# Attention logits of a graph network with edges on partitions, the gathered rows added by VectorE in PSUM instead of a TensorE product with the identity

## The chip, the cores and the metric

One NeuronCore of a Trainium2 chip. The metric is device time in microseconds (us) of one execution; the median of several runs is compared. TensorE (PE), VectorE (DVE), ScalarE (ACT), GpSimd (POOL) and SyncE (SP) run their own instruction streams in program order and meet only at semaphores. DMAs are issued here by SP, ACT and POOL. All numbers are float32 unless said otherwise.

## The reference, cut to what matters

The whole is a chain of four graph layers over 6250 nodes and 106250 edges, the edges sorted by their target. The change touches only the first, a GATv2 network of two attention layers (8 heads of 16 channels, then 1 head of 64), and of each layer only the logits:

```
xl = (x @ Wl + bl).reshape(N, heads, out_ch)
xr = (x @ Wr + br).reshape(N, heads, out_ch)
e = jax.nn.leaky_relu(xl[src] + xr[dst], NEG_SLOPE)
logits = jnp.einsum('ehc,hc->eh', e, att)
m = jax.ops.segment_max(logits, dst, num_segments=N)
```

For every edge, a row of xl (by its source) and a row of xr (by its target) are added, bent by a leaky relu with slope 0.2, multiplied by the vector att, and summed over the channels of each head.

## The kernel before

**Tiles and groups.** Sorted edges are cut into 880 tiles of 128 edges (P = 128), so that all edges of a tile have their target in one block of 128 nodes. GT = 4 tiles make a group; there are 220 groups (GROUPS). The width of a row is W = H * C: 128 in the first layer, 64 in the second. gat_logits runs once a layer, so there are two logit stages in the kernel, the first from about 170 to 1331 us, the second from about 2010 to 3165 us. All stages are separated by barriers over all engines.

**The pipeline.** pipeline (L119) writes the whole order out: in step t it issues each piece of the list at L2052 for group t - late, in the order of the list. A piece holds instructions for one engine, with its waits. So an engine's stream is: step by step, in each step its own pieces in the order of the list. An engine that waits in a piece also holds back all its later pieces. RING is 4, DEEP is 12.

**What one group goes through before.** POOL gathers 4 x 128 rows of xl from DRAM by indirect DMA into one of 12 slots of R (gather_rows, L1121), which come free when the slot is stored to `kept` (semaphore kept). SP fetches `locals`, the place of each edge's target in its block, spread over all partitions (fetch_locals, L1887). DVE compares them with the partition number to a one-hot matrix OHT, node by edge (turned_hots, L1894). ACT copies the block's rows of xr (copy_blocks, L1902). PE then makes the sum transposed, channels on partitions and 512 edges in the free direction, by two products per tile into PSUM: xr rows times one-hot (L1915) and the gathered rows times the identity (L1916). ACT writes 0.2 times that sum to Z (scale_down, L1922) and DVE takes the maximum of both (leaky, L1928). PE multiplies by att, which gives the logits with edges on partitions (weigh, L1936); ACT copies them behind the rows in the slot (copy_logits, L1942); PE turns them (turn_logits, L1947), ACT copies the turned rows (copy_rows, L1954). SP stores the slot, rows and logits, to `kept` (keep, L2035) and the turned logits to `heads` (store_rows: four DMAs a group in the first layer, L2045, one in the second, L2042).

**What runs beside it.** In the first 160 steps of the first stage and the first 140 of the second, DVE also works on twins (L1992, L1996): for 80 and 70 of the later groups of edges it compares every edge of a group with every other, half a group a step, to sum the weights of equal edges. For a pair of steps, n, SP fetches the keys and weights (fetch_keys, L1964 and L1965, in every second step; there are two buffers, and it waits for twins of pair n - 2), and PE spreads the weights over the partitions (spread_weights, L1975). In every third step of the first stage, ACT issues a DMA that fills a part of the adjacency matrix with zeros, mostly 1.8 MB (fill_one, L271). When its gathers are done POOL merges four groups of weights into the adjacency matrix (L1202), which ends the stage.

The lines of the wait in fetch_keys, which the change does not touch:

```
n, g = q // 2, own[q // 2]
wait(sp, S("twins"), 2 * GT * (n - 1))
settle(sp, "sync")
```

Of the kernel before, what the change touches and what calls it, by code (L numbers as in the profile page):

```python
# [136 lines left out]
def gnn(nc, A, out):  # L137
    S = Sems(nc)
    ve, ac, pe, po, sp = nc.vector, nc.scalar, nc.tensor, nc.gpsimd, nc.sync
    with ExitStack() as ctx:  # L140
# [114 lines left out]
        def wide(a, n=NB):  # L255

            return a.unsqueeze(1).broadcast_to([P, n, a.shape[1]])
# [1589 lines left out]
        def gat_logits(tab, XR, H, C, half):  # L1847
# [3 lines left out]
            area = BUF[2][:, :, :]  # L1851
            Z = area[0:W, 0:3 * GT, :].rearrange("p (r t) e -> p r (t e)", r=3)
            LOC = area[:, 3 * GT:6 * GT, :].rearrange("p b e -> p (b e)").bitcast(BF16).rearrange(
                "p (r t e) -> p r t e", r=6, t=GT)
            KEYS = area[:, 6 * GT:8 * GT, :].rearrange("p (r t) d -> p r t d", r=2)
            WROW = area[0:1, 8 * GT:10 * GT, :].rearrange("p (r t) d -> p r t d", r=2)
            JUNK = area[:, 10 * GT:11 * GT + GT // 2, :].rearrange("p b d -> p (b d)").bitcast(BF16).rearrange(
                "p (r t d) -> p r t d", r=3, t=GT)
            TH = GT * H
            runs = 1 if H == 1 else GT  # L1860
            LROW = area[0:TH, 12 * GT - 2:12 * GT + 1, :]
            OHT = G[:, :, :, :].rearrange("p r t d -> p (r t d)")[:, 0:4 * GT * P].rearrange(
                "p (r t e) -> p r t e", r=4, t=GT)
            own = range(NEAR + SEGMENTS[half][0], NEAR + SEGMENTS[half][1])
# [4 lines left out]
            tail = ACC[:, DEEP * GT * (W + H):DEEP * GT * (W + H) + GT * W]  # L1869
            XRB = [OH[:, 0, :, 0:W], OH[:, 1, :, 0:W], tail.rearrange("p (t w) -> p t w", t=GT)]  # L1870


            with ExitStack() as ps:
                picked = [psum(ps, f"picked{i}", [P, GT * P]) for i in range(4)]
                both = [psum(ps, f"lcol{i}", [P, 4 * P]) for i in range(2)]
                lcol, lrow = ([b[:, i * 2 * P:(i + 1) * 2 * P] for b in both] for i in range(2))
                later_mask = psum(ps, "later_mask", [P, GT, P])
                wspread = psum(ps, "wspread", [P, GT, P])
# [11 lines left out]
                def turned_hots(q, slot, turn):  # L1890

                    ve.wait_ge(S(f"locals{q % 6}"), 16 * (q // 6 + 1))
                    wait(ve, S("picked"), q - 3)
                    ve.tensor_scalar(OHT[:, slot], LOC[:, q % 6], iota_col[:, 0:1], None, ALU.is_equal  # L1894
                                     ).then_inc(S("oht"), 1)

                def copy_blocks(q, slot, turn):

                    wait(ac, S("picked"), q - 2)
                    blocks = blocks_of(ACTE, q)  # L1900
                    for j in range(GT):
                        m = ac.activation(XRB[q % 3][:, j, :], XR[:, bass.ds(blocks[j], 1), 0:W].rearrange(  # L1902
                            "p a d -> p (a d)"), ACT.Copy)
                    m.then_inc(S("blocks"), 1)

                def pick(q, slot, turn):


                    wait(pe, S("leaky"), q - 3)
                    pe.wait_ge(S("oht"), q + 1)  # L1910
                    pe.wait_ge(S("blocks"), q + 1)
                    gathered(pe, q)
                    for j in range(GT):
                        z = picked[slot][0:W, j * P:(j + 1) * P]
                        pe.matmul(z, XRB[q % 3][:, j, :], OHT[:, slot, j, :], start=True, stop=False)  # L1915
                        m = pe.matmul(z, R[:, q % DEEP, j, :], ident[:, :], start=False, stop=True)  # L1916
                    m.then_inc(S("picked"), 1)

                def scale_down(q, slot, turn):
                    ac.wait_ge(S("picked"), q + 1)  # L1920
                    wait(ac, S("weighed"), q - 2)
                    ac.activation(Z[:, q % 3], picked[slot][0:W, :], ACT.Copy, scale=SLOPE).then_inc(S("scaled"), 1)  # L1922

                def leaky(q, slot, turn):

                    z = Z[:, q % 3]
                    ve.wait_ge(S("scaled"), q + 1)
                    ve.tensor_tensor(z, z, picked[slot][0:W, :], ALU.max).then_inc(S("leaky"), 1)  # L1928

                def weigh(q, slot, turn):  # L1930

                    pe.wait_ge(S("leaky"), q + 1)

                    wait(pe, S("lcopied"), q - 1)
                    for j in range(GT):
                        m = pe.matmul(lcol[slot % 2][:, j * H:(j + 1) * H], Z[:, q % 3, j * P:(j + 1) * P], attT[0:W, 0:H],  # L1936
                                      start=True, stop=True)
                    m.then_inc(S("weighed"), 1)

                def copy_logits(q, slot, turn):  # L1940
                    ac.wait_ge(S("weighed"), q + 1)
                    ac.activation(LOGIT[:, q % DEEP, :], lcol[slot % 2][:, 0:TH], ACT.Copy).then_inc(S("logit"), 1)  # L1942

                def turn_logits(q, slot, turn):
                    pe.wait_ge(S("logit"), q + 1)
                    wait(pe, S("lcopied"), q - 1)
# [1000 lines left out]
```

## Time and profile before

| | |
|---|---|
| median of three timed runs | 6820.97 us (6815.06 to 6830.7) |
| profiled execution: time, span | 6828.82 us, 6827.0 us |
| mean granted TensorE clock | 0.828 of full speed |
| PE busy | 5443.0 us, 80% |
| POOL busy | 4613.3 us, 68% |
| DVE busy | 3749.9 us, 55% |
| ACT busy | 2054.2 us, 30% |
| first gather of stage one, last merge of it starts | 172.52 us, 1329.58 us |

How to read it: busy time is the sum over a span in which stages of very different limits follow one another, so a share of the whole says nothing on one stage. SP has no busy time in the profile; its DMA issues are seen in the timeline. A timeline line gives start, duration, engine, line, operation, out<-in, shapes and count, and in brackets how long the engine stood idle before it and what ended that. "SPq" is SyncE's queue of issues; a wait of any engine is on the helper's line L253.

### The profile page before, as it was taken

Reading aid. Unit: us, or ns where it says so; the run is one execution under the profiler, and the core shown is the slowest. Engines: PE = TensorE matmul, PEld = TensorE weight load, DVE = VectorE, ACT = ScalarE, POOL = GpSimd, SP = SyncE. Lnnn points to the kernel's source line nnn. Section 1 sums busy time; section 2 is a strip of 40 time slices with the busy share of each in tenths; the row PEclk is TensorE's granted clock in tenths of the full one; section 3 lists DMA queues with packets and bytes.
Section 4 is the critical chain, followed back from the end, with each engine's and each line's share of the span. In section 5 each row is a group of like instructions: output and inputs, shape, how many; then the busy total and the mean of one; then the engine's idle time right before and its main releaser. Section 6 shows DMA issues by size and latency. Waiting matters only on the chain. (4 is left out here: it accounts for less than half of the span.)

```text
span 6827.0 us, 111490 instructions
## 1 busy us (share of the span) xinstructions
PE 5443.0 (80%) x29547; PEld 4347.1 (64%) x29547; DVE 3749.9 (55%) x13028; ACT 2054.2 (30%) x6776; POOL 4613.3 (68%) x4354
## 2 busy tenths in 40 slices
PE   3899998537779999886886996555555699999998
PEld 2777887536667777775775995555555455555555
DVE  7555562389975555223887445555555644344343
ACT  4333333259943323333995003111111300000000
POOL 1777677778857777777886761777777267276473
PEclk9777678769967767776997998767777799999999
DMA  5888875556634444333444784555545189899997
GB/s 202 262 273 273 258 227 156 125 99 141 142 65 104 106 100 108 82 79 54 76 76 117 284 288 141 170 151 150 151 149 149 49 291 306 289 307 301 302 305 256
DMA packets 896505, 1223.10 MB, mean 179 GB/s; under 512 B 229324, under 2 KB 633952, under 8 KB 882906
## 3 DMA queue, kind: packets, MB, share of 16 engines
q1 hardware_dynamic: 601246, 881.23, 40.0%
q0 software_dynamic: 206208, 217.12, 16.0%
q10 hardware_dynamic: 88428, 117.57, 5.1%
q8 instruction: 252, 4.13, 0.2%
q14 instruction: 371, 3.04, 0.1%
HBM read 979.26 MB, written 237.38 MB: 178 GB/s over the span
## 5 line engine op out<-in xcount | busy, mean ns | idle before, releaser
L1121 POOL DMA_INDIRECT ACC<-table,TABS x1760 | 1694.2, 963 | 625.8 <-issue 599.4
L1436 POOL DMA_INDIRECT BUF<-table,TABS x840 | 797.4, 949 | 593.9 <-issue 246.3
L1202 POOL DMA_INDIRECT adjacency<-TABS x600 | 966.6, 1611 | 308.1 <-issue 271.5
L1739 POOL DMA_INDIRECT TABS<-table,SPOT_SRC x836 | 845.7, 1012 | 317.9 <-issue 317.9
L1916 PE MATMUL picked<-ident,ACC 128*128 128x128 f32 (+1 forms) x3520 | 888.6, 345 | 0.0
L1915 PE MATMUL picked<-G,OH 128*128 128x128 f32 (+1 forms) x2352 | 613.9, 353 | 175.6 <-DMA ACC<-table,TABS 123.3
L1762 PE MATMUL pre<-wmat,BUF 128*128 128x128 f32 x1672 | 341.2, 368 | 479.0 <-DVE BUF L1772 443.3
L2299 PE MATMUL asum<-BUF 128*128 128x144 f32 x3520 | 570.0, 308 | 162.6 <-DVE BUF L2277 157.5
L1916 PEld LDWEIGHTS picked<-ident,ACC 128*128 128x128 f32 (+1 forms) x3520 | 668.6, 220 | 0.0
L1762 PEld LDWEIGHTS pre<-wmat,BUF 128*128 128x128 f32 x1672 | 294.0, 264 | 523.2 <-issue 484.1
L1915 PEld LDWEIGHTS picked<-G,OH 128*128 128x128 f32 (+1 forms) x2352 | 426.8, 216 | 313.9 <-issue 287.8
L2299 PEld LDWEIGHTS asum<-BUF 128*128 128x128 f32 x3520 | 483.9, 200 | 193.4 <-issue 181.8
L1936 PEld LDWEIGHTS lcol<-attT,BUF 128*128 128x128 f32 (+1 forms) x3520 | 546.9, 235 | 57.7 <-issue 55.1
L2245 ACT ACTIVATE BUF<-iota_row,TABS 128x128 f32<-128x128 f32 x1760 | 555.2, 386 | 23.3 <-PEq L95 23.3
L1936 PE MATMUL lcol<-attT,BUF 128*128 128x8 f32 (+1 forms) x3520 | 553.0, 280 | 2.7 <-ACT BUF L1954 2.7
L1928 DVE TENSOR_TENSOR BUF<-BUF,picked 128x512 f32<-128x512 f32 (+1 forms) x440 | 298.1, 678 | 428.0 <-ACT BUF L1922 423.7
L1151 DVE TENSOR_TENSOR ACC<-ACC,asum 128x144 f32 (+1 forms) x1760 | 463.0, 263 | 102.0 <-PE asum L2299 21.1
L1992 DVE SCALAR_TENSOR_TENSOR BUF<-BUF,TABS,wspread 128x128 bf16<-128x128 f32 (+1 forms) x600 | 324.6, 541 | 347.3 <-PE wspread L1975 217.3
L1942 ACT ACTIVATE ACC<-lcol 128x32 f32<-128x32 f32 (+1 forms) x440 | 81.7, 186 | 1256.5 <-PE lcol L1936 1251.7
L1894 DVE TENSOR_SCALAR G<-BUF,iota_col 128x512 f32<-128x512 bf16 x440 | 219.7, 500 | 422.2 <-DMA BUF<-locals 418.0
L1778 ACT ACTIVATE BUF<-BUF 128x512 f32<-128x512 f32 x209 | 131.8, 630 | 973.3 <-DVE BUF L1772 973.3
L1772 DVE TENSOR_TENSOR BUF<-pre,TABS 128x512 f32<-128x512 f32 x209 | 144.6, 692 | 490.3 <-DMA TABS<-table,SPOT_SRC 460.9
(432 smaller groups left out, 10275.5 us busy)
## 6 DMA issues: line engine op xcount, KB each, us to landing
TABS<-adjacency SPq DMA_DIRECT2D x272, 512.0 KB
BUF<-in_edge_pair SPq DMA_DIRECT2D x836, 128.0 KB
BUF<-adjacency SPq DMA_DIRECT2D x102, 1024.0 KB
BUF<-adjacency SPq DMA_DIRECT2D x204, 512.0 KB
adjacency<-zeros ACTq DMA_DIRECT2D x44, 1792.0 KB
G<-adjacency SPq DMA_DIRECT2D x136, 512.0 KB
kept<-ACC SPq DMA_DIRECT2D x220, 272.0 KB
G<-kept SPq DMA_DIRECT2D x220, 272.0 KB
```

The lines of the kernel that those rows point to most:

```text
L1121: po.indirect_dma_start(rows[:, slot, j, 0:width], None, tab, bass.IndirectOffsetOnAxis(ap=SRC[:, q * GT + j:q * GT + j + 1], axis=0)).the ...
L1151: ve.tensor_tensor(at, at, self.from_[:, j, 0:self.width], ALU.add).then_inc(S("added"), 1)
L1202: po.indirect_dma_start(adj_flat, bass.IndirectOffsetOnAxis(ap=PLACE[:, k:k + 1], axis=0), TOTAL[:, k:k + 1], None, compute_op=ALU.add).th ...
L1436: po.indirect_dma_start(R[:, q % deep_ring, j, :], None, table, bass.IndirectOffsetOnAxis(ap=SRC[:, k:k + 1], axis=0)).then_inc(S(f"gather ...
L1739: po.indirect_dma_start(R[:, g % RD, j, :], None, table, bass.IndirectOffsetOnAxis(ap=SPOT_SRC[:, k:k + 1], axis=0)).then_inc(S(f"gathered ...
L1762: m = pe.matmul(pre[g % FREE][:, j, :], PAIR[:, g % PD, j, 0:D], wmat[:, :], start=True, stop=True)
L1915: pe.matmul(z, XRB[q % 3][:, j, :], OHT[:, slot, j, :], start=True, stop=False)
L1916: m = pe.matmul(z, R[:, q % DEEP, j, :], ident[:, :], start=False, stop=True)
L1936: m = pe.matmul(lcol[slot % 2][:, j * H:(j + 1) * H], Z[:, q % 3, j * P:(j + 1) * P], attT[0:W, 0:H], start=True, stop=True)
L1992: ve.scalar_tensor_tensor(JUNK[:, at % 3, 0:j + 1, :], KEYS[:, n % 2, 0:j + 1, :], KEY[:, k:k + 1], wspread[:, 0:j + 1, :], ALU.is_equal, ...
L2245: ac.activation(HOT[:, slot, j, :], iota_row[:, :], ACT.Abs, scale=-1.0, bias=LOCAL[:, bass.ds(q * GT + j, 1)]).then_inc(S("gap"), 1)
L2299: m = pe.matmul(sums[slot % 2][:, j, 0:WIDE], HOT[:, slot, j, :], RHS[:, slot, j, :], start=True, stop=True)
```

## The change

The logits are now made with edges on partitions from the start. The one-hot becomes the stationary operand and the rows of xr the moving one, so PE writes the picked rows of xr as 128 edges by W for each of four tiles into one PSUM bank. The product with the identity is gone: DVE adds the gathered rows to the picked ones in PSUM (add_rows). ACT's 0.2-fold copy goes to a small SBUF buffer, DVE's maximum is written back to PSUM, DVE multiplies by att, spread over the tiles, into SBUF (weigh), and sums over each head's channels straight into the slot behind the rows (add_up). copy_blocks, copy_logits and PE's product with att are gone; turn_logits and copy_rows stay, with four places in one PSUM bank and eight row buffers.

The one-hots move from DVE (one compare) to ACT (two passes: the distance from the partition number, then 1 less it cut at 0), six buffers in place of four. Lateness changes: pick 1 to 2, add_rows 4, scale_down 2 to 5, leaky 3 to 5, weigh 4 to 5 (now DVE), add_up 5, twins 4 to 5, turn_logits 5 to 6, copy_rows 5 to 9, keep 5 to 6, store_rows 6 to 10. fetch_locals (0), fetch_keys (2) and spread_weights (3) stay; wspread has two PSUM buffers now. The diff, without the layout of buffers:

```diff
+            FREE, HD, LD = 4, 6, 8
+            LEAKY_LATE, TURN_LATE, ROWS_LATE = 5, 6, 9
...
                 def turned_hots(q, slot, turn):
 
-                    ve.wait_ge(S(f"locals{q % 6}"), 16 * (q // 6 + 1))
-                    wait(ve, S("picked"), q - 3)
-                    ve.tensor_scalar(OHT[:, slot], LOC[:, q % 6], iota_col[:, 0:1], None, ALU.is_equal
-                                     ).then_inc(S("oht"), 1)
-
-                def copy_blocks(q, slot, turn):
-
-                    wait(ac, S("picked"), q - 2)
-                    blocks = blocks_of(ACTE, q)
+                    ac.wait_ge(S(f"locals{q % 6}"), 16 * (q // 6 + 1))
+                    wait(ac, S("picked"), q - HD + 1)
+                    ac.activation(OHT[q % HD], LOC[:, q % 6], ACT.Abs, scale=-1.0, bias=iota_col[:, 0:1]
+                                  ).then_inc(S("gap"), 1)
+                    ac.wait_ge(S("gap"), q + 1)
+                    ac.activation(OHT[q % HD], OHT[q % HD], ACT.Relu, scale=-1.0, bias=1.0).then_inc(S("oht"), 1)
+
+                def pick(q, slot, turn):
+
+
+                    blocks = blocks_of(PE, q)
+                    wait(pe, S("weighed"), q - FREE + 1)
+                    pe.wait_ge(S("oht"), q + 1)
                     for j in range(GT):
-                        m = ac.activation(XRB[q % 3][:, j, :], XR[:, bass.ds(blocks[j], 1), 0:W].rearrange(
-                            "p a d -> p (a d)"), ACT.Copy)
-                    m.then_inc(S("blocks"), 1)
-
-                def pick(q, slot, turn):
-
-
-                    wait(pe, S("leaky"), q - 3)
-                    pe.wait_ge(S("oht"), q + 1)
-                    pe.wait_ge(S("blocks"), q + 1)
-                    gathered(pe, q)
-                    for j in range(GT):
-                        z = picked[slot][0:W, j * P:(j + 1) * P]
-                        pe.matmul(z, XRB[q % 3][:, j, :], OHT[:, slot, j, :], start=True, stop=False)
-                        m = pe.matmul(z, R[:, q % DEEP, j, :], ident[:, :], start=False, stop=True)
+                        z = picked[q % FREE][:, j * W:(j + 1) * W]
+                        m = pe.matmul(z, OHT[q % HD][:, j, :],
+                                      XR[:, bass.ds(blocks[j], 1), 0:W].rearrange("p a d -> p (a d)"), start=True, stop=True)
                     m.then_inc(S("picked"), 1)
 
+                def add_rows(q, slot, turn):
+                    z = picked[q % FREE][:, 0:GT * W]
+                    ve.wait_ge(S("picked"), q + 1)
+                    gathered(ve, q)
+                    ve.tensor_tensor(z, z, whole[:, q % DEEP, 0:GT * W], ALU.add).then_inc(S("summed"), 1)
+
                 def scale_down(q, slot, turn):
-                    ac.wait_ge(S("picked"), q + 1)
-                    wait(ac, S("weighed"), q - 2)
-                    ac.activation(Z[:, q % 3], picked[slot][0:W, :], ACT.Copy, scale=SLOPE).then_inc(S("scaled"), 1)
+                    ac.wait_ge(S("summed"), q + 1)
+                    wait(ac, S("leaky"), q - 1)
+                    ac.activation(SMALL[:, q % 2], picked[q % FREE][:, 0:GT * W], ACT.Copy, scale=SLOPE
+                                  ).then_inc(S("scaled"), 1)
 
                 def leaky(q, slot, turn):
-
-                    z = Z[:, q % 3]
+                    z = picked[q % FREE][:, 0:GT * W]
                     ve.wait_ge(S("scaled"), q + 1)
-                    ve.tensor_tensor(z, z, picked[slot][0:W, :], ALU.max).then_inc(S("leaky"), 1)
+                    ve.tensor_tensor(z, z, SMALL[:, q % 2], ALU.max).then_inc(S("leaky"), 1)
 
                 def weigh(q, slot, turn):
 
-                    pe.wait_ge(S("leaky"), q + 1)
...
+                    ve.wait_ge(S("leaky"), q + 1)
+                    wait(ve, S("logits"), q)
+                    ve.tensor_tensor(weighted, picked[q % FREE][:, 0:GT * W].rearrange("p (t w) -> p t w", t=GT),
+                                     wide(att[:, 0:W], GT), ALU.mult).then_inc(S("weighed"), 1)
+
+                def add_up(q, slot, turn):
+
+                    ve.wait_ge(S("weighed"), q + 1)
+                    wait(ve, S(f"kept{q % DEEP}"), 16 * (q // DEEP))
+                    ve.tensor_reduce(LOGIT[:, q % DEEP, :], weighted.rearrange("p t (h c) -> p (t h) c", h=H), AX_X, ALU.add
+                                     ).then_inc(S("logits"), 1)
...
-                pipeline(nc, [(gather_rows, 0), (fetch_locals, 0), (fetch_keys, 2), (fill_one, 0), (copy_blocks, 0),
-                              (turned_hots, 1), (pick, 1), (scale_down, 2), (leaky, 3), (twins, 4), (weigh, 4), (copy_logits, 4),
-                              (turn_logits, 5), (spread_weights, 3), (copy_rows, 5), (keep, 5), (store_rows, 6)])
+                pipeline(nc, [(gather_rows, 0), (fetch_locals, 0), (fetch_keys, 2), (fill_one, 0), (turned_hots, 1),
+                              (pick, 2), (add_rows, LEAKY_LATE - 1), (scale_down, LEAKY_LATE), (leaky, LEAKY_LATE), (weigh, LEAKY_LATE), (add_up, LEAKY_LATE), (twins, 5),
+                              (turn_logits, TURN_LATE), (spread_weights, 3), (copy_rows, ROWS_LATE), (keep, TURN_LATE),
+                              (store_rows, ROWS_LATE + 1)])
```

keep waits for the semaphore logits where it waited for logit; turn_logits too.

## Rows read from the trace of the kernel before

**Rows 1.** Windows of 50 us, one in each logit stage while twins run.
```profile
core 0: us, PE busy (x) PEld busy (x) DVE busy (x) ACT busy (x) POOL busy (x), PEclk, DMA share, GB/s
500.00:550.00 50.00, 44.80 (x276) 37.57 (x276) 28.51 (x95) 20.24 (x76) 38.12 (x40) 0.80 0.88 277
2400.00:2450.00 50.00, 50.00 (x264) 39.68 (x263) 28.87 (x99) 15.96 (x70) 38.12 (x40) 0.70 0.42 105
```

**Rows 2.** Source view of L1121, POOL's row gathers: waits (us, times) until a slot was kept.
```profile
  DMA kept<-ACC: 26.4, 34
```

**Rows 3.** Timeline of POOL: first and last gather of stage one, last merge.
```profile
172.52 0.96 POOL L1121 DMA_INDIRECT ACC<-table,TABS  x1 [68.76 <-issue]
...
1296.10 0.94 POOL L1121 DMA_INDIRECT ACC<-table,TABS  x1 [0.30 <-issue]
...
1329.58 1.55 POOL L1202 DMA_INDIRECT adjacency<-TABS  x1 [0.30 <-issue]
```

**Rows 4.** Waits of SyncE's own queue, 200 to 1010 us.
```profile
SPq L253 <- DVE BUF L1996: 23.7, 20, 2.5
```

**Rows 5.** Timeline of SyncE's DMA issues in stage one.
```profile
200.87 1.13 SPq L1964 DMA_DIRECT2D BUF<-key_and_weight  x1
...
406.91 0.39 SPq L1964 DMA_DIRECT2D BUF<-key_and_weight  x1
...
409.96 0.34 SPq L1887 DMA_DIRECT2D BUF<-locals  x1
...
614.84 0.39 SPq L1964 DMA_DIRECT2D BUF<-key_and_weight  x1
...
617.27 3.49 SPq L2045 DMA_DIRECT2D heads<-BUF  x4
620.87 1.32 SPq L1887 DMA_DIRECT2D BUF<-locals  x1
...
1010.90 0.39 SPq L1964 DMA_DIRECT2D BUF<-key_and_weight  x1
```

**Rows 6.** Groups of ScalarE by shape (columns as in the page's part 5).
```profile
L2252 ACT ACTIVATE BUF<-BUF 128x512 f32<-128x512 f32 x440 | 273.5, 622 | 0.0
...
L1922 ACT ACTIVATE BUF<-picked 128x512 f32<-128x512 f32 x220 | 126.5, 575 | 11.4 <-PE picked L1916 11.4
...
L1665 ACT ACTIVATE OH<-ACC,span 128x512 f32<-128x512 f32 x17 | 12.3, 722 | 761.7 <-DVE ACC L1588 758.5 <-DVE BUF L1545 3.3
```

**Rows 7.** Groups of VectorE by shape; the last line is the source view of L2048.
```profile
L1928 DVE TENSOR_TENSOR BUF<-BUF,picked 128x512 f32<-128x512 f32 x220 | 149.6, 680 | 131.7 <-ACT BUF L1922 127.3 <-issue 4.3
...
L1785 DVE TENSOR_TENSOR BUF<-BUF 128x512 f32<-128x512 f32 x209 | 142.9, 684 | 0.0
...
L2095 DVE TENSOR_REDUCE st<-BUF 128x136 f32<-128x2176 f32 x2 | 4.8, 2420 | 0.1
...
L2048 DVE COPY later_mask<-beyond x2: 694/694/695, 171.8 to 2009.5; 128x512 f32<-128x512 f32 x2
```

**Rows 8.** Timeline of VectorE in stage one, idle time and releaser in brackets.
```profile
415.12 0.49 DVE L1894 TENSOR_SCALAR G<-BUF,iota_col 128x512 f32<-128x512 bf16 x1 [1.03 <-DMA BUF<-locals]
...
612.80 0.60 DVE L1992 SCALAR_TENSOR_TENSOR BUF<-BUF,TABS,wspread 128x384 bf16<-128x384 f32 x1
...
614.67 0.08 DVE L1996 DVE_READ_ACCUMULATOR BUF<-BUF,TABS,later_mask 128x1 f32 x1
...
627.41 0.49 DVE L1894 TENSOR_SCALAR G<-BUF,iota_col 128x512 f32<-128x512 bf16 x1 [4.59 <-DMA BUF<-locals]
```

**Rows 9.** Timelines of SyncE and, last line, VectorE in stage two.
```profile
2441.26 0.37 SPq L1964 DMA_DIRECT2D BUF<-key_and_weight  x1
...
2443.40 0.34 SPq L1887 DMA_DIRECT2D BUF<-locals  x1
...
2985.21 0.33 SPq L1887 DMA_DIRECT2D BUF<-locals  x1
...
2988.30 0.49 DVE L1894 TENSOR_SCALAR G<-BUF,iota_col 128x512 f32<-128x512 bf16 x1 [1.48 <-DMA BUF<-locals]
```

More of the change, by code:

```diff
@@ L1850, in gat_logits @@
             W = H * C
[L1851 to L1858, printed above, removed]
             TH = GT * H
             runs = 1 if H == 1 else GT
[L1861 to L1862 removed]
+            FREE, HD, LD = 4, 6, 8
+            LEAKY_LATE, TURN_LATE, ROWS_LATE = 5, 6, 9
+            area = BUF[2][:, :, :]
+            LOC = area[:, 0:3 * GT, :].rearrange("p b e -> p (b e)").bitcast(BF16).rearrange(
+                "p (r t e) -> p r t e", r=6, t=GT)
+            KEYS = area[:, 3 * GT:5 * GT, :].rearrange("p (r t) d -> p r t d", r=2)
+            WROW = area[0:1, 5 * GT:7 * GT, :].rearrange("p (r t) d -> p r t d", r=2)
+            JUNK = area[:, 7 * GT:8 * GT + GT // 2, :].rearrange("p b d -> p (b d)").bitcast(BF16).rearrange(
+                "p (r t d) -> p r t d", r=3, t=GT)
+            LROW = [area[P // 4 * (i % 4):P // 4 * (i % 4) + TH, 8 * GT + 2 + i // 4, :] for i in range(LD)]
+            SMALL = area[:, 10 * GT:12 * GT, :].rearrange("p b e -> p (b e)")[:, 0:2 * GT * W].rearrange(
+                "p (r x) -> p r x", r=2)
+            four = G[:, :, :, :].rearrange("p r t d -> p (r t d)")[:, 0:4 * GT * P].rearrange(
                 "p (r t e) -> p r t e", r=4, t=GT)
+            OHT = [four[:, i] for i in range(4)] + [OH[:, i] for i in range(2)]
+            assert len(OHT) == HD
             own = range(NEAR + SEGMENTS[half][0], NEAR + SEGMENTS[half][1])
@@ L1935, in weigh @@
[L1935 to L1942, printed above, removed]
+                    ve.wait_ge(S("leaky"), q + 1)
@@ L1944, in turn_logits @@
                 def turn_logits(q, slot, turn):
-                    pe.wait_ge(S("logit"), q + 1)
-                    wait(pe, S("lcopied"), q - 1)
-                    m = pe.matmul(lrow[slot % 2][0:TH, 0:P], LOGIT[:, q % DEEP, :], ident[:, :], start=True, stop=True)
-                    m.then_inc(S("lrow"), 1)
+                    pe.wait_ge(S("logits"), q + 1)
+                    wait(pe, S("lcopied"), q - 3)
+                    pe.matmul(lrow[q % 4], LOGIT[:, q % DEEP, :], ident[:, :], start=True, stop=True
+                              ).then_inc(S("lrow"), 1)
@@ L1950, in copy_rows @@
                 def copy_rows(q, slot, turn):
                     ac.wait_ge(S("lrow"), q + 1)
-                    wait(ac, S(f"stored{q % 3}"), 16 * runs * (q // 3))
-                    ac.activation(LROW[:, q % 3, :], lrow[slot % 2][0:TH, 0:P], ACT.Copy).then_inc(S("lcopied"), 1)
+                    wait(ac, S(f"stored{q % LD}"), 16 * runs * (q // LD))
+                    ac.activation(LROW[q % LD], lrow[q % 4], ACT.Copy).then_inc(S("lcopied"), 1)
                 def fetch_keys(q, slot, turn):
@@ L1972, in spread_weights @@
                     pe.wait_ge(S(f"keys{n % 2}"), 32 * (n // 2 + 1))
-                    wait(pe, S("twins"), 2 * GT * n)
-                    pe.matmul(wspread[:, :, :].rearrange("p t e -> p (t e)"), ones[0:1, :],
+                    wait(pe, S("twins"), 2 * GT * (n - 1))
+                    pe.matmul(wspread[n % 2][:, :, :].rearrange("p t e -> p (t e)"), ones[0:1, :],
                               WROW[:, n % 2].rearrange("p t e -> p (t e)"), start=True, stop=True
@@ L2032, in keep @@
                 def keep(q, slot, turn):
-                    sp.wait_ge(S("logit"), q + 1)
+                    sp.wait_ge(S("logits"), q + 1)
                     settle(sp, "sync")
@@ L2060, in gat_logits @@
                     sp.wait_ge(S(f"kept{s}"), 16 * (-(-(GROUPS - s) // DEEP)))
-                for s in range(3):
-                    sp.wait_ge(S(f"stored{s}"), 16 * runs * (-(-(GROUPS - s) // 3)))
+                for s in range(LD):
+                    sp.wait_ge(S(f"stored{s}"), 16 * runs * (-(-(GROUPS - s) // LD)))
             S.end_stage()
```

20 lines of the change are left out of this document (9 added, 11 removed).

## The prediction

> **What bounds the kernel now.** The profiled execution took 6828.82 us with a span of 6827.0 us, so 1.8 us lie around the span; the median of the three timed runs is 6820.97 us, 7.9 us lower. I make the sum against 6828.82 and take 7.9 off at the end. The change touches only the two logit stages, and stages are separated by barriers, so only the length of those two counts. I read first the busy time of each engine in a stretch of either stage [rows 1]: PE is busiest (44.8 and 50.0 of 50 us), POOL shows 38, DVE 28.5 to 28.9. Then POOL's own rows [rows 2, 3]: the 880 gathers of the first stage run from 172.52 to 1296.10 us; with the 26.4 us taken off in which they waited for a kept ring slot, that is (1296.10 - 172.52 - 26.4) / 879 = 1.248 us each, 0.3 of it the issue gap, or 4.99 us a group. So POOL's issue, not PE, sets the pace, and 220 x 4.99 = 1098 us is the floor of a stage; PE at its low clock is level with it and loses the 26.4 us. Four merge groups on POOL follow until 1329.58 + 1.55 = 1331.1 us [rows 3] and end the stage.
>
> Last I read SyncE, because all its DMAs are issued in program order. In every second step it waits in fetch_keys for twins, and behind that wait stand keep, store_rows and the next fetch_locals. Before, this wait is rarely last: 23.7 us in 20 of the 80 pairs [rows 4]. The keys of the 3rd and of the 80th pair go out at 200.87 and 1010.90 us [rows 5], 77 pairs of steps, 10.52 us each.
>
> **The change, part by part.** Call a step of the pipeline t, and E(t) the end of DVE's work in it.
>
> PE loses four identity products and four logit products a group and keeps four picks and one turn. That is off the path: POOL has the pace. Its worth is at most the 26.4 us of ring waits. copy_blocks and copy_logits leave ACT; two passes of 128x512 come: Abs with a column as bias, nearest row 0.722 us (also a column bias), and Relu, 0.622 us, the same function and shape in a later stage; scale_down stays at 0.575 us [rows 6]. ACT's work per step is 1.34 + 0.58 + 0.27 for the row copy, 2.2 us, under 4.99.
>
> DVE loses the one-hots and gains add_rows, weigh and add_up beside leaky. Prices: 0.680 us for a 128x512 pass with one PSUM input; a copy into PSUM is 0.694; a reduction of 2176 elements 2.420, so 1.05 ns an element from the 0.680 at 512; I take 0.69 for each of the four [rows 7]. Twins of one step run from 612.80 to 614.75 us, 1.95 us [rows 8]. DVE's step is 4 x 0.69 + 1.95 = 4.7 us, just under 4.99: as an engine DVE doesn't bind. The working in PSUM costs nothing by these rows: 0.680 with PSUM against 0.684 on SBUF alone [rows 7]. The Trainium skill, "VectorE: DVE Perf Modes", section on the TRN2 errata, speaks against it: it gives DVE 120 cycles of fixed cost from PSUM and 58 from SBUF. By its figures leaky and weigh would add an estimated 0.13 us to the loop below, some 10 us in the whole; the rows show none of it.
>
> What decides is a wait. twins moves from late 4 to late 5, while fetch_keys stays at late 2 with the same count: SP's step t (even) now waits for twins of DVE's step t, where it waited for step t - 1. fetch_locals(t+1) is queued behind it on SP. And the one-hots that need those locals are now on ACT in step t + 2, ahead of scale_down(t-3), without which DVE's leaky of step t + 2, and so E(t+2), can't come. That closes a loop over two steps, through engines none of which is full:
>
> - E(t) to the keys' issue 0.09 us: a READ_ACCUMULATOR ends at 614.75, keys go at 614.84 [rows 5, 8].
> - Keys to the next locals' issue on SP (two keys, keep, four head stores): 409.96 - 406.91 = 3.05 us, and to the landing, seen by the one-hot that it released at 415.12 (fetches and one-hots counted off from the stage's start), 8.21 us in all. With the landing under light load in the second stage, 2988.30 - 2985.21 = 3.09, it would be 6.1. When a fill of the adjacency is being issued on ACT's queue, every third step, the four stores take 3.49 in place of about 1.3 and the locals' issue 1.32 in place of 0.34: 627.41 - 614.84 = 12.57, less some 0.9 in which keep waited for its logit, 11.7 us [rows 5, 8]. A clean passage is taken at 3.05 + 4.1 = 7.2 (between landings of 3.09 and 5.16); one in three at 11.7 gives 8.7. As the same bytes then spread over a third more time than the 0.88 of DMA share in [rows 1], I take 8.1; ends 6.1 and 11.7.
> - One-hots 1.34, scale_down 0.58.
> - In DVE: leaky, weigh, add_up, twins 3 x 0.69 + 1.95 - 0.08 of overlap = 3.94. Three more hand-overs at about 0.06: 0.18.
>
> Sum 0.09 + 8.1 + 1.34 + 0.58 + 3.94 + 0.18 = 14.2 us for two steps, against POOL's 9.98. Beside it, DVE's step t + 1 and add_rows are hidden. Ends: 12.2 and 17.8.
>
> First stage: 77 pairs x 14.2 = 1093, so the 80th keys go at 200.9 + 1093 = 1294 in place of 1010.9. There POOL is held by the ring of 12: group 166 waits for kept(154), issued 1 us behind those keys and landed some 3 later, 1298. After that the loop is gone (no keys), and 54 groups at 4.99 take 270: gathers end at 1568 in place of 1296.10 + 1.25 = 1297.35, **+271 us**. The merges then follow as before and cover the longer drain of the pipeline (stores at late 10 in place of 6, four steps of some 2.8 us of DVE work; cover 34 us; without it about 11 us). The other waits added (kept before add_up, oht and weighed before pick) look back 12 and 4 steps and stay hidden.
>
> Second stage (H = 1, W = 64): the SP part is 2443.40 - 2441.26 = 2.14 us, one store in place of four [rows 9]; landing 3.1 to 3.6; one-hots 1.34; the passes have 256 elements, an estimated 0.36 for scale_down and 3 x 0.42 + 1.95 - 0.08 = 3.1 on DVE; hand-overs 0.27: some 10.5 against 9.98. 67 pairs x 0.5 = 35 us of lag; the ring holds 12 x 4.99 = 60 us, less a group's way from gather to kept (an estimated 21: 5 issue, 3 landing, two steps, 3 to store), 39. So POOL hardly stalls: **+3 us**, ends 0 and +45 (loop 11.2).
>
> 6828.8 + 271 + 3 - 7.9 = **7095 us**.
>
> **Rivals.** (a) *Faster, PE was the bound*: the loop closes within 9.98 us and PE's relief gives back the ring waits: 6828.8 - 26.4 - 7.9 = 6795 us. For it: PE at 45 to 50 of 50 us and the ring waits. Against: it decides at a loop under 9.98, and 3.05 + 3.09 + 1.34 + 0.58 + 3.94 alone make 12.0 in the first stage. The Trainium skill, "Perfetto Trace Analysis", Identifying the Most-Contended Engine, would have the busiest engine optimized first, which here is PE, and so gives this side; the rows of POOL's even gathers speak against PE as the bound. (b) *No difference*: SP runs behind less than I read, or the ring's slack covers most of the lag (it would have to be a loop of about 10.8): 6808 to 6834 us. (c) *Much slower*: the fill's issue on ACT falls just ahead of the blocked SP, since ACT reaches fill_one while it waits for these locals, so two of three passages are stretched: 10.2 in place of 8.1, loop 16.3, 77 x 2.1 = 162 more: 7257 us. (d) That the change doesn't do what it says is excluded for PE: the products are gone from the code.
>
> **How the numbers follow.** The forecast case, loops of 12.2 to 15.5 us in the first stage, gives 271 - 154 = +117 to 271 + 100 = +371 us, and up to +45 from the second: 6940 to 7240, chance 0.80. (a) 0.06, (b) 0.03, (c) 0.11. The range is the forecast case's own, with 0.2 left out on both sides. 0.2% is 14 us and about what a measurement of this kernel can tell from no change. Faster 0.06, same 0.03, slower 0.91.
>
> **What would show it.** Right: the first stage some 270 us longer, the second within 50; keys going out every 14 us in the first stage until about 1290 us and each 0.1 us behind the end of twins; DVE idle some 4 us in every second step, ended by scale_down; POOL waiting for kept until then, and back at 4.99 a group after; PE half busy. Wrong: keys at 10 us a pair (then (a)); leaky released by something else than scale_down; DVE passes over PSUM well above 0.7 us; or landings under 3 us once PE's and DVE's timing has shifted.

## The result, and the profile after

The changed kernel takes 6986.02 us (median; 6977.19 to 6992.48) against 6816.33 us for the kernel before, a ratio of 1.0249 with an interval of 1.0236 to 1.0262, or +170 us. The forecast was 7095 us: the sign and the loop behind it were right, its size was not. The profiled execution of after has a span of 6973.7 us, 146.7 over that of before. Cut at the first and the last gather of either stage:

| stretch | before, us | after, us | difference | forecast |
|---|---|---|---|---|
| start to first gather of stage one | 172.5 | 174.2 | +1.7 | 0 |
| gathers of stage one | 1124.5 | 1312.4 | +187.9 | +271 |
| from there to the first gather of stage two | 713.1 | 698.4 | -14.8 | 0 |
| gathers of stage two | 1122.4 | 1106.4 | -16.0 | +3 |
| the rest | 3694.4 | 3682.4 | -12.1 | 0 |

The third and the fifth stretch hold work that the change doesn't touch. Over the changed kernel and the ten experiments they take 698 to 724 and 3677 to 3688 us. What moves them by some 10 us from one profiled run to the next wasn't looked for, and their -27 us are not put down to the change. The profiled runs lie 12 us above the median before and 10.5 below it after, which is why their difference is 23 us under that of the medians.

The head of the page of after, then its windows in the stretches of [rows 1], same columns:

```profile
span 6973.7 us, 97372 instructions
...
PE 4790.0 (69%) x22507; PEld 3503.6 (50%) x22507; DVE 4186.2 (60%) x13908; ACT 2191.6 (31%) x5456; POOL 4578.1 (66%) x4354
```
```profile
500.00:550.00 50.00, 26.36 (x78) 15.72 (x78) 34.95 (x95) 14.22 (x27) 27.14 (x30) 0.50 0.74 237
2400.00:2450.00 50.00, 34.58 (x110) 20.94 (x110) 31.39 (x110) 19.45 (x40) 37.81 (x41) 0.50 0.39 98
```

In the first stage no engine is busy for more than 35 of 50 us: PE falls from 44.8 to 26.4, POOL from 38 to 27 (30 gathers in place of 40). That no engine is full would fit a loop of waits; the turn shown below is what shows the loop. In the second stage POOL does 41 gathers in place of 40. PE, with less to do, is granted 0.50 in both windows, its lower level of 1.2 GHz, where it had 0.80 and 0.70; hardly anyone waits for it (VectorE 4.7 us in all of stage one, in the row of L1919 below).

POOL's waits for a kept slot, the source view that answers to [rows 2], and its first and last gather of stage one, as [rows 3]:

```profile
  DMA kept<-ACC: 245.4, 109
```
```profile
174.19 0.95 POOL L1121 DMA_INDIRECT ACC<-table,TABS  x1 [70.23 <-issue]
...
1485.63 0.94 POOL L1121 DMA_INDIRECT ACC<-table,TABS  x1 [0.30 <-issue]
```

POOL waited 26.4 us before and 245.4 now, 231.2 of these in stage one. Who held the slots is read from SyncE's own waits between 200 and 1215 us, as [rows 4] (us, times, longest):

```profile
SPq L253 <- DVE BUF L1998: 537.3, 77, 8.8
```

Before, the wait for twins cost SyncE 23.7 us in 20 of the pairs; now 537.3 us, in every one of the 77. One turn of the loop, with the third and the eightieth keys around it, in the timelines of SyncE, VectorE and ScalarE, as [rows 5] and [rows 8], put in order of time:

```profile
198.97 0.37 SPq L1966 DMA_DIRECT2D BUF<-key_and_weight  x1
...
569.03 0.09 DVE L1998 DVE_READ_ACCUMULATOR BUF<-BUF,TABS,later_mask 128x1 f32 x1
569.20 0.39 SPq L1966 DMA_DIRECT2D BUF<-key_and_weight  x1
569.64 0.57 SPq L1967 DMA_DIRECT2D BUF<-key_and_weight  x1
570.32 0.38 SPq L2037 DMA_DIRECT2D kept<-ACC  x1
570.80 1.37 SPq L2047 DMA_DIRECT2D heads<-BUF  x4
572.29 0.34 SPq L1891 DMA_DIRECT2D BUF<-locals  x1
...
573.55 0.70 DVE L1919 TENSOR_TENSOR picked<-picked,ACC 128x512 f32<-128x512 f32 x1
575.85 0.72 ACT L1898 ACTIVATE G<-BUF,iota_col 128x512 f32<-128x512 bf16 x1 [7.62 <-DMA BUF<-locals]
576.60 0.63 ACT L1901 ACTIVATE G<-G 128x512 f32<-128x512 f32 x1
577.25 0.60 ACT L1924 ACTIVATE BUF<-picked 128x512 f32<-128x512 f32 x1
577.88 0.70 DVE L1930 TENSOR_TENSOR picked<-picked,BUF 128x512 f32<-128x512 f32 x1 [3.63 <-ACT BUF L1924]
...
579.09 0.37 ACTq L271 DMA_DIRECT2D adjacency<-zeros  x1
...
581.82 0.09 DVE L1998 DVE_READ_ACCUMULATOR BUF<-BUF,TABS,later_mask 128x1 f32 x1
...
581.99 0.39 SPq L1966 DMA_DIRECT2D BUF<-key_and_weight  x1
...
1211.67 0.39 SPq L1966 DMA_DIRECT2D BUF<-key_and_weight  x1
```

It is read downwards: twins end at 569.12; keys go 0.08 us later; locals 3.09 after them; ScalarE's Abs starts 3.56 after that, when the locals have landed; one-hots until 577.23, scale_down until 577.85; VectorE, idle for 3.63 us, goes on at 577.88 and ends its twins at 581.91, 12.79 us after the last time. Over the 77 pairs between 198.97 and 1211.67 us a turn takes 13.15 us, where [rows 5] gave 10.52. And the fill of the adjacency (L271) goes out at 579.09, 9.9 us after the keys, when the locals have long landed, and 2.9 us ahead of the next keys.

The passes by shape in stage one, as [rows 6] and [rows 7], VectorE, then ScalarE:

```profile
L1919 DVE TENSOR_TENSOR picked<-picked,ACC 128x512 f32<-128x512 f32 x220 | 153.0, 696 | 92.4 <-DMA ACC<-table,TABS 87.7 <-PE picked L1911 4.7
L1930 DVE TENSOR_TENSOR picked<-picked,BUF 128x512 f32<-128x512 f32 x218 | 151.3, 694 | 319.1 <-ACT BUF L1924 319.0
L1936 DVE TENSOR_TENSOR ACC<-picked,att 128x512 f32<-128x512 f32 x218 | 150.7, 691 | 7.5
L1943 DVE TENSOR_REDUCE ACC<-ACC 128x32 f32<-128x512 f32 x218 | 149.6, 686 | 7.4
...
L1924 ACT ACTIVATE BUF<-picked 128x512 f32<-128x512 f32 x219 | 129.9, 593 | 66.1 <-DVE picked L1919 62.7
L1898 ACT ACTIVATE G<-BUF,iota_col 128x512 f32<-128x512 bf16 x148 | 106.8, 721 | 493.4 <-DMA BUF<-locals 492.3
L1901 ACT ACTIVATE G<-G 128x512 f32<-128x512 f32 x148 | 93.2, 630 | 4.7
```

Every pass has the price that was taken for it. The group of the gathers in stage two, first of the kernel before, then of after (busy and mean ns behind the bar, then idle time):

```profile
L1121 POOL DMA_INDIRECT ACC<-table,TABS x880 | 854.5, 971 | 272.3 <-issue 272.3
```
```profile
L1121 POOL DMA_INDIRECT ACC<-table,TABS x880 | 830.4, 944 | 280.3 <-issue 266.1 <-DMA kept<-ACC 14.2
```

A gather got 27 ns shorter: 854.5 - 830.4 = 24 us, less 8 us of longer idle time (280.3 - 272.3), is the -16 us of that stage. This the forecast did not have.

### The profile page after: what moved, and what is told of

Its sections match the earlier page's. It is cut to its first block and busy times, and to the rows that moved or that the text cites. A ratio compares the mean times of both kernels' runs of the same rounds, so it can differ in the third digit from the quotient of the medians.

```text
span 6973.7 us, 97372 instructions
## 1 busy us (share of the span) xinstructions
PE 4790.0 (69%) x22507; PEld 3503.6 (50%) x22507; DVE 4186.2 (60%) x13908; ACT 2191.6 (31%) x5456; POOL 4578.1 (66%) x4354
## 5 line engine op out<-in xcount | busy, mean ns | idle before, releaser
L1121 POOL DMA_INDIRECT ACC<-table,TABS x1760 | 1661.4, 944 | 831.9 <-issue 586.6
L1911 PE MATMUL picked<-BUF,G 128*128 x2368 | 595.8, 433 | 292.2 <-DVE ACC L1936 270.2
L1911 PEld LDWEIGHTS picked<-BUF,G 128*128 128x128 f32 x2368 | 526.1, 327 | 531.8 <-issue 531.8
L1977 PE MATMUL wspread<-BUF,ones 1*128 1x512 f32 x300 | 310.4, 1136 | 587.5 <-DMA BUF<-key_and_weight 551.6
L1930 DVE TENSOR_TENSOR picked<-picked,BUF 128x512 f32<-128x512 f32 (+1 forms) x440 | 246.5, 560 | 556.4 <-ACT BUF L1924 556.2
L1151 DVE TENSOR_TENSOR ACC<-ACC,asum 128x144 f32 (+1 forms) x1760 | 463.0, 263 | 87.5 <-issue 10.5
L1898 ACT ACTIVATE G<-BUF,iota_col 128x512 f32<-128x512 bf16 x296 | 213.4, 721 | 830.4 <-DMA BUF<-locals 827.6
L1919 DVE TENSOR_TENSOR picked<-picked,ACC 128x512 f32<-128x512 f32 (+1 forms) x440 | 247.7, 563 | 340.0 <-DMA ACC<-table,TABS 332.9
L1977 PEld LDWEIGHTS wspread<-BUF,ones 1*128 1x128 f32 x300 | 74.4, 306 | 657.5 <-DMA BUF<-key_and_weight 656.8
L1350 PE MATMUL sums<-ACC,BUF 128*128 128x128 f32 x3332 | 386.6, 276 | 24.2 <-DMA BUF<-adjacency 14.5
L1567 DVE TENSOR_TENSOR BUF<-BUF,turned 128x128 f32 x560 | 161.2, 288 | 394.1 <-PE turned L1473 327.8
L1350 PEld LDWEIGHTS sums<-ACC,BUF 128*128 128x128 f32 x3332 | 379.9, 193 | 25.9 <-DMA BUF<-adjacency 14.9
```

What stands on the lines that cost most here:

```text
L1121: po.indirect_dma_start(rows[:, slot, j, 0:width], None, tab, bass.IndirectOffsetOnAxis(ap=SRC[:, q * GT + j:q * GT + j + 1], axis=0)).the ...
L1151: ve.tensor_tensor(at, at, self.from_[:, j, 0:self.width], ALU.add).then_inc(S("added"), 1)
L1350: m = pe.matmul(sums[:, j, 0:P], RA[n % len(RA)][:, (i * w + j) * P:(i * w + j + 1) * P], xw[:, b + i, :], start=b + i == 0, stop=b + i == ...
L1911: m = pe.matmul(z, OHT[q % HD][:, j, :], XR[:, bass.ds(blocks[j], 1), 0:W].rearrange("p a d -> p (a d)"), start=True, stop=True)
L1977: pe.matmul(wspread[n % 2][:, :, :].rearrange("p t e -> p (t e)"), ones[0:1, :], WROW[:, n % 2].rearrange("p t e -> p (t e)"), start=True, ...
```

## Experiments

Each is the changed kernel with the edit shown, unless another base is named. By a passage I mean the time from a pair's keys to the landing of the next locals; its mean is over the 77 pairs between the third and the eightieth keys of stage one, as is the pitch.

**Twins at late 4.**

```diff
-(add_up, LEAKY_LATE), (twins, 5),
+(add_up, LEAKY_LATE), (twins, 4),
```

> The changed kernel with one number put back: twins at late 4 in place of 5. Theory (the two-step loop from the end of DVE's step over SP's keys and locals and ACT's one-hots back to DVE): SP's wait for twins now looks one DVE step further back, the loop spans three steps and closes in about 8.9 us a pair, under POOL's 9.98. Keys go out every 10.0 to 10.6 us in stage one in place of 13.15, the gathers of stage one take 1100 to 1130 us in place of 1312, POOL's ring wait falls from 214 to under 40 us, the time is 6790 to 6835 us. Rival 1 (DVE as an engine binds: four passes and twins, part of them on PSUM): nothing on DVE is taken away, so the pitch stays at 13 and the time within 30 us of 6986. Rival 2 (the landing of the locals under more DMA load binds): part only, 6880 to 6940 us.

Measured: 6759.69 us, 0.9915 of the kernel before (0.9888 to 0.9941). Third and eightieth keys, and what POOL waited for at L1121 in both stages (us, times):

```profile
192.69 0.37 SPq L1966 DMA_DIRECT2D BUF<-key_and_weight  x1
...
960.78 0.39 SPq L1966 DMA_DIRECT2D BUF<-key_and_weight  x1
```
```profile
  issue: 609.2, 1760
```

(960.78 - 192.69) / 77 = 9.98 us a pair, which is POOL's own pace, and not one wait for a slot (stage one of the changed kernel had 231.2 us of them; the 214 of the expectation is too low). The passage isn't shorter (7.94 us in the mean, against 7.05), the passes are the same: with one number the whole loss is gone, 226 us. It lands 30 us under the expected band, so more is won here than the loop alone; see the gathers, below.

**ScalarE's order.**

```diff
-(turned_hots, 1), (pick, 2), (add_rows, LEAKY_LATE - 1), (scale_down, LEAKY_LATE),
+(scale_down, LEAKY_LATE), (turned_hots, 1), (pick, 2), (add_rows, LEAKY_LATE - 1),
```

> The changed kernel with ScalarE's order altered: scale_down ahead of the one-hots in each step; twins stay at late 5. Theory: the same loop, cut at ACT in place of SP: DVE's leaky no longer waits behind the Abs that waits for locals in the same step, only behind those of the step before, so again three steps and no stall above 9.98: pitch 10.0 to 10.6, time 6790 to 6835 us, as with twins at late 4. If the loop closes in another way than through ACT's order (DVE full, or SP's queue by itself), pitch stays at about 13 and the time at 6986 within 30 us. Keys may still go out 0.1 us behind the end of twins in many pairs.

Measured: 6760.0 us, 0.9912 (0.9877 to 0.9947), pitch 9.99 us. Cut at its other end, the loop is gone as well, though keys still go 0.09 us behind twins in most pairs. SyncE's waits for twins, 231.8 us in 73 pairs here, cost nothing, as nothing comes back from them within the step.

**PE's product with the identity back, latenesses as they are.**

```diff
+                    gathered(pe, q)
...
-  ..., start=True, stop=True)
+  ..., start=True, stop=False)
+                        m = pe.matmul(z, ident[:, :], R[:, q % DEEP, j, :], start=False, stop=True)
...
-(pick, 2), (add_rows, LEAKY_LATE - 1), (scale_down, LEAKY_LATE),
+(pick, 2), (scale_down, LEAKY_LATE),
```

scale_down waits for picked in place of summed.

> The changed kernel with the gathered rows added by PE's product with the identity (four more products a group, pick waits for the gathers) and add_rows gone from DVE; all latenesses stay. Theory: add_rows runs while DVE waits for scale_down, so its 0.70 us are off the loop: pitch 13.0 to 13.3, time 6960 to 7010 us, DVE idle about 0.7 us longer a step. Rival (DVE's added pass in PSUM is what costs): 0.70 us on each of 220 steps of stage one back, up to 150 us: 6835 us, pitch about 11.8.

Measured: 6989.22 us, 1.0253 (1.0217 to 1.0289); pitch 13.28, passage 7.16. The addition that gives the change its name is off the loop: 0.70 us less on VectorE in each step changes nothing.

**One-hots back on VectorE.**

```diff
-                    ac.activation(OHT[q % HD], LOC[:, q % 6], ACT.Abs, scale=-1.0, bias=iota_col[:, 0:1]
-                                  ).then_inc(S("gap"), 1)
-                    ac.wait_ge(S("gap"), q + 1)
-                    ac.activation(OHT[q % HD], OHT[q % HD], ACT.Relu, scale=-1.0, bias=1.0).then_inc(S("oht"), 1)
+                    ve.tensor_scalar(OHT[q % HD], LOC[:, q % 6], iota_col[:, 0:1], None, ALU.is_equal
+                                     ).then_inc(S("oht"), 1)
```

Its two waits move to VectorE too.

> The changed kernel with the one-hots back on DVE (one compare of 0.49 us in place of ACT's Abs 0.72 and Relu 0.63), first in DVE's step. Theory: the loop keeps SP and landing (7.05), loses 1.35 of one-hots and 0.59 of scale_down, which no longer stands behind them, and gains 0.49 and add_rows 0.70, now behind the wait: 0.09 + 7.05 + 0.49 + 0.70 + 3.94 + 0.12 = 12.4 us a pair in place of 13.15: 77 x 0.75 = 58 us less, 6928 us, 6905 to 6950. Rival 1 (DVE as an engine binds): 0.49 us more on each of 220 steps, 7094 us. Rival 2 (ACT's work as such binds): the pitch falls to POOL's 10, 6800 us.

Measured: 6996.29 us, 1.0265 (1.0226 to 1.0303); pitch 13.29 in place of 12.4. A miss, by one term: the passage went from 7.05 to 8.12 us. With it the sum would have been 13.5. Both rivals fall too (7094 and 6800 us). In the changed kernel none of the 77 passages holds the issue of a fill; here 24 do, and take 10.6 us, the 53 others 7.0. The two runs that follow put the issues of fills into passages and out of them.

**Fills in odd steps, and fills in even steps**, both on top of the edit before:

```diff
-                    if q % 3 == 0 and units_left:
+                    if q % 6 in (1, 3) and units_left:
```

and (0, 2) for even.

> The changed kernel with the one-hots on DVE, and the fills of the adjacency, as many as before, issued by ACT in odd steps only. In the run with the one-hots on DVE 24 of 77 passages from keys to locals held the issue of a fill and took 10.6 us, the 53 others 7.0. Theory: what stretches a passage is the issue of a fill inside it, which here comes in even steps. With odd steps no passage has one: 7.0 in the mean in place of 8.1, pitch 12.2 in place of 13.3, 6996 - 77 x 1.1 = 6911 us (6890 to 6935). Rival (the bytes of the fills on the DMA engines stretch it, whenever they are issued): pitch 13.3, 6996 us.

> The same with all fills in even steps. Theory: some 48 of 77 passages hold the issue of a fill: (48 x 10.6 + 29 x 7.0) / 77 = 9.2 us in place of 8.1, pitch 14.4, 6996 + 77 x 1.1 = 7080 us (7050 to 7110). Rival (bytes, whenever issued): 13.3, 6996 us.

Measured: 7052.5 us for odd, 6926.48 us for even. I had the parity the wrong way round (ScalarE issues the fill of step t + 3, not t + 2, right behind the keys of step t), but the rival as put, bytes whenever issued, falls, as the time follows when the fill is sent. Odd steps, timelines of SyncE, ScalarE and VectorE:

```profile
716.55 0.39 SPq L1964 DMA_DIRECT2D BUF<-key_and_weight  x1
...
717.59 0.38 ACTq L271 DMA_DIRECT2D adjacency<-zeros  x1
...
718.15 3.67 SPq L2045 DMA_DIRECT2D heads<-BUF  x4
721.93 1.20 SPq L1891 DMA_DIRECT2D BUF<-locals  x1
...
726.86 0.59 DVE L1898 TENSOR_SCALAR G<-BUF,iota_col 128x512 f32<-128x512 bf16 x1 [5.47 <-DMA BUF<-locals]
```

Even steps:

```profile
639.45 0.37 ACTq L271 DMA_DIRECT2D adjacency<-zeros  x1
...
643.34 0.39 SPq L1964 DMA_DIRECT2D BUF<-key_and_weight  x1
...
645.29 2.24 SPq L2045 DMA_DIRECT2D heads<-BUF  x4
647.64 0.34 SPq L1891 DMA_DIRECT2D BUF<-locals  x1
...
651.49 0.49 DVE L1898 TENSOR_SCALAR G<-BUF,iota_col 128x512 f32<-128x512 bf16 x1 [3.33 <-DMA BUF<-locals]
```

With a fill issued 1 us behind the keys, the four stores take 3.67 us, the locals' issue 1.20, and the whole 10.3 us; with one issued 3.9 us ahead of them, the whole takes 8.2. That doesn't tell the issue of a fill from its bytes. From the start of the stores to the end of the locals' issue, the queue of the fills moved this in the odd run (718.15 to 723.13 us), then in the even run (645.29 to 647.98; packets, MB, share of the 16 DMA engines):

```profile
q10 hardware_dynamic: 596, 1.22, 63.0%
```
```profile
q10 hardware_dynamic: 5, 0.01, 1.0%
```

In the even run the bytes were as good as through when the stores began. A fill's bytes in flight beside the stores explain the two runs as well as its issue does, and the changed kernel speaks for them: 24 of its 77 passages have a fill issued 2.1 to 3.0 us ahead of the keys, so that its bytes reach into them, and take 8.1 us in the mean, though no fill is issued in them; 24 with one issued 4.8 to 5.3 us ahead take 6.7, and the 29 others 6.5. Over the stage:

| run | passages with a fill's issue in them, of 77 | passage, us | pitch, us | pitch less passage |
|---|---|---|---|---|
| fills even | 0 | 7.15 | 12.30 | 5.15 |
| fills every third | 24 | 8.12 | 13.29 | 5.17 |
| fills odd | 48 | 8.81 | 13.97 | 5.16 |
| changed kernel | 0 | 7.05 | 13.15 | 6.10 |
| with PE's identity | 0 | 7.16 | 13.28 | 6.12 |

The last column is what the loop spends on engines: the same within 0.02 us in three runs that differ in the passage alone. So in these three the pitch is the passage plus a constant, one for one, whatever stretches the passage.

**Keys a step earlier.**

```diff
-(fetch_keys, 2)
+(fetch_keys, 1)
```

> The changed kernel with fetch_keys at late 1 in place of 2: SP's wait looks one DVE step further ahead, so the loop (13.15 us a pair in the changed kernel) closes over a single step and the other step of the pair comes on top. Theory: pitch 13.15 + 4.75 (four passes and twins) = 17.9 us in stage one and 10.6 + 3.7 = 14.3 in stage two: 77 x 4.75 = 366 and 67 x 3.7 = 248 us more, 6986 + 614 = 7600 us (7540 to 7650). Rival (the pitch is set by the work of an engine or by landings, not by where the wait looks): pitch 13.2 and 10.6, 6986 us.

Measured: 7512.1 us, 1.1021 (1.0999 to 1.1043). Keys, and POOL's wait for slots:

```profile
198.51 0.37 SPq L1966 DMA_DIRECT2D BUF<-key_and_weight  x1
...
1498.89 0.39 SPq L1966 DMA_DIRECT2D BUF<-key_and_weight  x1
```
```profile
  DMA kept<-ACC: 794.1, 176
```

The pitch is 16.89 us in stage one (17.9 expected) and 14.04 in stage two (14.3). The loop closes over one step, as said; the miss in stage one is again the passage, 6.20 us in place of 7.05 now that less goes on beside it: 16.89 - 6.20 - 6.10 = 4.59 for the other step, 4.75 expected. The time is under the expected 7540 to 7650 us for this reason.

**With the loop open: one-hots on VectorE.** Twins at late 4, and the edit to turned_hots shown above.

> Twins at late 4 and the one-hots back on DVE, so that the loop is open and only the engine of the one-hots differs from the run with twins at late 4 (6760 us, gathers 0.945 us each). Theory: DVE's compare of bf16 slows POOL's gather issue where both run at once; in the kernel before a gather of stage two took 0.971 us in the mean, and 1.047 where it met the compare, against 0.944 where DVE was idle. So gathers of 0.951 to 0.971 us, ring waits near 0, stages longer by 6 to 24 us each: 6775 to 6805 us. Rival (the engine of the one-hots is indifferent while the loop is open): gathers 0.945, 6755 to 6768 us. Rival (DVE, now 5.2 us a step, binds over POOL's 4.99): ring waits appear and stage one takes 1140 us or more.

Measured: 6778.78 us, 0.9942 (0.9925 to 0.9958), 19 us over the run with twins at late 4. The gathers' group in stage two, of twins at late 4 alone and then of this run:

```profile
L1121 POOL DMA_INDIRECT ACC<-table,TABS x880 | 832.0, 945 | 272.3 <-issue 272.3
```
```profile
L1121 POOL DMA_INDIRECT ACC<-table,TABS x880 | 838.9, 953 | 272.3 <-issue 272.3
```

6.9 us there and 836.0 - 832.6 = 3.4 in stage one are some 10 of the 19 us; the intervals of the two ratios leave room for the rest. The compare on VectorE does slow the gathers.

**The same compare as a tensor_tensor**, on top of the edits before.

```diff
-                    ve.tensor_scalar(OHT[q % HD], LOC[:, q % 6], iota_col[:, 0:1], None, ALU.is_equal
+                    ve.tensor_tensor(OHT[q % HD], LOC[:, q % 6], iota_col[:, 0:1].unsqueeze(1).broadcast_to([P, GT, P]),
+                                     ALU.is_equal)
```

> As the run with twins at late 4 and the one-hots on DVE (gathers 0.950 us each in stage one and 0.953 in stage two), but the compare is a tensor_tensor against the partition number spread over the row, in place of a tensor_scalar with it as a scalar. Theory (what slows a gather is the one-source form of the compare, which holds something that POOL needs too): gathers 0.943 to 0.946 us in both stages, the compare about 0.69 us in place of 0.49. Rival (any work of DVE on these buffers slows the gathers, the more the longer it lasts): 0.953 us and above in stage two. The time is no judge: DVE's step becomes 4.7 + 0.7 = 5.4 us, over POOL's 4.99 while twins run, so stage one may grow by up to 60 us: 6760 to 6820 us.

Measured: 6812.34 us, 0.9997 (0.9983 to 1.001). My theory falls. The gathers' group in stage two and the compare's:

```profile
L1121 POOL DMA_INDIRECT ACC<-table,TABS x880 | 863.7, 982 | 272.3 <-issue 272.3
...
L1898 DVE TENSOR_TENSOR G<-BUF,iota_col 128x512 f32<-128x512 bf16 x296 | 202.7, 685 | 6.6 <-DMA BUF<-locals 6.5
```

982 ns, more than with the one-source compare. The 53 us over twins at late 4 are there: 863.7 - 832.0 = 31.7 in stage two and 854.9 - 832.6 = 22.3 in stage one. The rival as I put it, any work of VectorE on these buffers, goes too far on the other side: four passes and twins run beside the gathers at 944 to 946 ns in every kernel with the one-hots on ScalarE. These have at most one tensor operand in SBUF besides PSUM ones, and add_up one in SBUF alone; the two compares work on SBUF alone, and elementwise. The Trainium skill, "SBUF — State Buffer", section Who interferes with whom, fits that in part: a VectorE operation with at most one SBUF input and outside the two-port modes doesn't contend with GpSimd, a tensor_scalar from SBUF to SBUF can, and one with two SBUF inputs does where GpSimd reads SBUF, as a gather does for its indices. The runs agree in which operations slow a gather. The same section infers that a tensor_tensor leaves the making of descriptors alone; if that holds for these gathers, it doesn't go with their 982 ns against 953, and the measurement decides. That it is the port was not measured by itself, nor how much of the 982 ns comes from the compare's length, 0.685 us in place of 0.49.

**With the loop open: PE's product in place of VectorE's add.** Twins at late 4, with the edit of the run with PE's identity.

> Twins at late 4, and the gathered rows added by PE's product with the identity in place of DVE's add. Theory: with the loop open POOL's issue sets the pace in both, so the engine of the add is worth nothing: pitch 9.98 to 10.1, gathers 0.945 us, ring wait under 10 us, 6750 to 6775 us. Rival (PE's products were what cost the kernel before its ring waits): the 17 to 26 us of ring waits come back, 6777 us or more.

Measured: 6759.47 us, 0.9916 (0.99 to 0.9932), the same as with VectorE's add to 0.2 us. Its window in stage two:

```profile
2400.00:2450.00 50.00, 50.00 (x186) 37.02 (x185) 29.80 (x106) 19.11 (x39) 37.80 (x41) 0.50 0.44 107
```

PE is busy for 50.00 of 50 us at its lower clock, and POOL still does its 41 gathers. PE full by its busy time is no bound here. In stage one of this run it is not full: 35.52 of 50 us from 500 to 550, where [rows 1] have 44.80.

## Why the prediction was right or wrong

**POOL's issue as the bound of before: right.** With the loop open, POOL waits for nothing and takes 1100 us a stage, with PE at 35 or at 50 of 50 us. One reading in it was off: the 26.4 us of ring waits were not all that stage one lost to others. Gathers of 954 ns there and 971 in stage two were themselves slowed by the one-hots; free, they are 944 to 946. That PE was what cost the 26.4 us is not shown by any run. The Trainium skill, "Perfetto Trace Analysis", Identifying the Most-Contended Engine, quoted for rival (a), has TensorE judged by its weight loads, not by the busy share of its matmuls. Of these, [rows 1] have 37.57 and 39.68 us against POOL's 38.12, so by it the two engines were about level, and it did not speak for PE alone.

**The prices of the passes: right.** 0.69 for each VectorE pass (0.686 to 0.696 measured), 1.34 for the one-hots (1.35), 0.58 for scale_down (0.59). A pass that reads and writes PSUM takes 10 ns more than the reduction from SBUF; the Trainium skill's figures in "VectorE: DVE Perf Modes", on the errata, quoted in the forecast (120 against 58 cycles of fixed cost), would make that difference several times larger, an estimated 65 ns at the 0.96 GHz of its table. The measurement decides.

**The loop, through twins, keys, locals, one-hots and scale_down: right**, and shown from both of its ends (twins back, scale_down first) and by its size (keys earlier). All but the passage was taken at 14.2 - 8.1 = 6.1 us; it is 6.10.

**The passage of 8.1 us: wrong, and the step that failed is "one in three at 11.7".** The rows of before were read rightly: there 25 of 77 passages have a fill issued in the 4 us behind their keys and take 12.0 us. But the pattern was carried over to a ScalarE that works in another order. Since the one-hots moved to it, ScalarE is itself stopped at the Abs until the locals have landed, so it can't issue a fill in the passage: it comes 6.8 us after the keys or later, 48 times of 48. So no passage is of the 11.7 us kind, and the mean is 7.05 us. 77 x (8.1 - 7.05) = 81 us of the 83 that stage one stayed under the forecast. That the 7.2 us of a clean passage comes so near this mean is luck: 7.05 is a mixture of 8.1 us, where a fill went out 2.1 to 3.0 us ahead of the keys, and 6.5 to 6.7 elsewhere. Rival (c) had two of three passages with a fill just ahead of the blocked SyncE. So it is, 48 of 77, but a fill sent ahead costs 0.2 to 1.5 us and not the 4.5 (11.7 - 7.2) that (c) took for it, so its 10.2 us fall.

**The second stage at +3 us: wrong.** Its loop was right (10.5 forecast, 10.63 measured) and the ring covered most of it. Missed was a gain of 27 ns a gather, 24 us. In the kernel before, the 233 gathers of stage two that overlapped a compare on VectorE take 1047 ns in the mean and the 647 others 944, so all of the gain lies where the compare was: 233 x 0.103 = 24 us. Put back by itself, with the loop open, the compare costs only 6.9 of these. The forecast had none of it, as it priced every engine by its own rows and not by what it does to POOL's.

**Rivals (a) and (b)** fall with the pitch of 13.15 us. Part of (a)'s gain is real once the loop is open: twins at late 4 is 55 us under the kernel before. 46 of it are the two stages: 30 of these from shorter gathers (839.7 - 832.6 and 854.5 - 832.0), the rest from ring waits in stage one that are gone. PE's relief is not the source of the 23 us of these in stage two: there a gather that meets no compare takes 944 ns in the kernel before too. For the ring waits it isn't settled: the last experiment gives PE only one of its two products back, and PE is less busy in its stage one than before.

**Versions that beat both** are the change with twins at late 4, 0.9915 of the kernel before, and the one with ScalarE's order altered, 0.9912.

## What to carry to other kernels

When one piece of a software pipeline is moved by a step, follow every wait that counts it, and from there the queue behind that wait, until you are back at the piece or out of the step: a loop over two steps can set the pace while every engine is idle for 30% of the time or more. When a price is taken from the old trace as a share ("one in three is stretched"), ask which engine's order makes that share, and whether the change moves that engine. And price an operation also by what it does to the engine that sets the pace: start-to-start times of that engine, with and without the operation beside it, are in the trace already.

## What was not expected

Issues on SyncE's queue take longer while a fill of 1.8 MB goes out on ScalarE's: four stores took 3.67 us with it beside them in the turn of the odd run, 1.37 without it in that of the changed kernel. Whether the fill's issue does this or its bytes in flight was not separated; the passages of the changed kernel speak for the bytes.

A gather on POOL takes 944 to 946 ns beside VectorE's four passes and twins. In stage two it takes 953 with a one-source compare of SBUF in every step, 982 with a two-source one. In the kernel before, the same one-source compare cost 971. Its gathers did not meet the compare more often or for longer: 233 of the 880 in stage two overlapped one, against 235 in the run at 953, with 385 and 389 ns of overlap for each compare. Those that did took 1047 ns in the mean, against 980. Why a meeting cost more there stays open.
